# An expert stage in steps of eight pages instead of four

**Profile.** The page is one execution under the profiler, slowest core; times in us unless marked ns, Lnnn a source line. Parts: engine busy times, 40 slices in busy tenths (PEclk is TensorE's granted clock), DMA queues, the critical chain, the costliest instruction groups (busy, mean ns, idle before and its releaser), DMA issues.

```text
span 2309.4 us, 35239 instructions
## 1 busy us (share of the span) xinstructions
PE 1521.3 (66%) x11142; PEld 793.2 (34%) x11142; DVE 1194.6 (52%) x4183; ACT 822.0 (36%) x1761; POOL 1138.7 (49%) x1190
## 2 busy tenths in 40 slices
PE   5668788887877778878865649323456565665720
PEld 2223333333333333333333436222344444444510
DVE  4758767777677776777753426152213221222262
ACT  1244444444444444444442213112233333333410
POOL 2001555556555555556554350455666665666355
PEclk9988777778787787778777569666566666676765
DMA  6586555555554555555325559556688878776752
GB/s 223 149 242 172 165 170 163 154 157 159 163 164 125 165 168 163 153 155 150 109 80 176 172 185 327 159 152 177 166 255 261 251 236 237 224 224 219 239 165 63
DMA packets 296966, 417.81 MB, mean 181 GB/s; under 512 B 46523, under 2 KB 155342, under 8 KB 296654
## 3 DMA queue, kind: packets, MB, share of 16 engines
q1 hardware_dynamic: 234062, 293.86, 43.8%
q0 software_dynamic: 32768, 67.17, 10.1%
q10 hardware_dynamic: 29952, 54.54, 6.5%
HBM read 234.24 MB, written 181.16 MB: 180 GB/s over the span
## 4 chain that ended last, share of the span: by engine, by line
PE 39%; DVE 20%; another core or an unknown queue 18%; issue 11%; ACT 4%; DMA 4%; POOL 2%; SPq 2%; ACTq 1%; POOLq 0%; DVEq 0%
DVE shelf L575 9%; PE bank L1478 6%; PE bank L715 6%; PE bank L1458 5%; PE bank L1436 4%; PE bank L565 3%; PE bank L892 2%; PE bank L459 2%; PE bank L652 2%; DVE xn L863 1%; POOL vh L1529 1%; DMA pages<-h,pos_s 1%; PE bank L664 1%; ACT prob L679 1%
## 5 line engine op out<-in xcount | busy, mean ns | idle before, releaser
L1529 POOL DMA_INDIRECT vh<-results,pos_all x512 | 496.7, 970 | 428.4 <-PE bank L1478 175.6
L789 POOL DMA_INDIRECT pages<-h,pos_s x512 | 500.1, 977 | 355.5 <-issue 126.2
L575 DVE CUSTOM_DVE_ANT_0 shelf<-bank,cb_all 128x512 bf16<-128x512 f32 (+3 forms) x1024 | 444.3, 484 | 189.6 <-PE bank L565 135.0
L679 ACT ACTIVATE prob<-bank 128x512 f32<-128x512 f32 x640 | 348.3, 595 | 412.8 <-PE bank L664 311.4
L1478 PE MATMUL bank<-prob,ke 64*128 64x128 f32 x1664 | 203.3, 380 | 343.3 <-issue 163.0
L1542 DVE TENSOR_REDUCE oT<-vh 128x128 f32<-128x1024 f32 x64 | 121.0, 1890 | 431.7 <-DMA out<-oT 333.4
L565 PE MATMUL bank<-km,qm 64*128 64x512 bf16 (+3 forms) x1024 | 214.4, 359 | 125.6 <-DVE rmax L575 84.5
L1478 PEld LDWEIGHTS bank<-prob,ke 64*128 64x128 f32 x1664 | 153.7, 256 | 404.7 <-issue 204.2
L715 PE MATMUL bank<-prob,v_ext 128*32 128x512 f32 (+3 forms) x2048 | 247.3, 565 | 1.9 <-issue 1.2
L1458 PE MATMUL bank<-qe,prob 128*64 128x128 f32 x1664 | 184.7, 359 | 84.4 <-issue 46.8
L1492 ACT ACTIVATE v_ext<-bank 128x256 f32<-128x256 f32 x360 | 121.8, 382 | 304.7 <-remote 162.4
(11 more groups left out here) (180 smaller groups left out, 1804.4 us busy)
## 6 DMA issues: line engine op xcount, KB each, us to landing
pages<-free_rows SPq DMA_DIRECT2D x52, 1024.0 KB
prob<-pages SPq DMA_DIRECT2D x208, 256.0 KB
results<-v_ext ACTq DMA_DIRECT2D x208, 256.0 KB
prob<-wexp SPq DMA_DIRECT2D x512, 96.0 KB
prob<-wpack SPq DMA_DIRECT2D x80, 256.0 KB
qm<-q_stacks SPq DMA_DIRECT2D x64, 256.0 KB
km<-k_stacks SPq DMA_DIRECT2D x64, 256.0 KB
qe<-q_stacks SPq DMA_DIRECT2D x64, 256.0 KB
```

Source lines behind the costliest of these rows:

```text
L575: last = e.tensor_tensor_reduce(out=masked[:, g % 2, c0:c0 + (i + 1) * P], in0=MX[g % 2][:, c0:c0 + (i + 1) * P], in1=mask_w[:, S - (i + 1 ...
L679: e.activation(prob[:, slot, :], ST[g % 3][:, :], ACT.Exp, scale=SCALE).then_inc(s_exa, 1)
L789: e.indirect_dma_start(out=pages, in_=h2[:, t, :], in_offset=None, out_offset=bass.IndirectOffsetOnAxis(ap=pos_s[:, t * TOPK + k:t * TOPK ...
L1529: e.indirect_dma_start(out=y8[:, i, k, :], out_offset=None, in_=results[0:ready * 4 * GRP * P, :], in_offset=bass.IndirectOffsetOnAxis(ap= ...
```

**Timings so far.**

| | before |
|---|---|
| median of 3 runs | 2323.34 us (2317.69 to 2331.51) |
| profiled execution's own time | 2311.21 us |
| its span | 2309.4 us |
| PE, DVE, ACT, POOL busy | 66%, 52%, 36%, 49% |
| moved | 417.81 MB, mean 181 GB/s |
| chain that ended last | PE 39%, DVE 20%, another core or an unknown queue 18%, issue 11% |

**Task.**

```python
h = layernorm(x) * (1 + ca) + sa
x = x + ga * attention(h)                     # 16 heads of 8, rotary, causal
h = layernorm(x) * (1 + cb) + sb
probs = sigmoid(h @ router_w.T + expert_bias)
top_w, top_idx = top_k(probs, 8)              # normalised, times 2.5
h1 = silu(einsum('th,eih->eti', h, w_gate))   # 160 experts, 64 x 128
routed = einsum('eti,ehi->th', h1 * combine.T[:, :, None], w_down)
shared = silu(h @ w_gate_shared.T) @ w_down_shared.T
out = x + gb * (routed + shared)
```

**Change tried.** A step handles two groups, eight pages. The row load and the result store of both groups are one transfer of 512 KB each. Gate products fill a whole PSUM bank, and one Silu of 512 columns takes it; down products fill two whole banks. The alternative banks of the groups above 62 are gone, and so are the second buffers of the Silu result. Transposes of the two groups go to two banks; VectorE copies the first and ScalarE the second until step 28, then ScalarE both. TensorE's order in a step becomes transposes (m), down (m - 2), gate (m - 1). Weight loads stay one or four per group; SyncE asks for a pair's when pair m - 4 is through its down product and the rows of pair m - 2 have landed.

```diff
+        NSTEP, SLOT, FIRST, SPREAD = NGRP // 2, DEEP // 2, 15, 16
         for g in range(4):
-                G = 4 * k + g
-                wait(e, s_Y, G - DEEP + 1)
-                if G >= DEEP:
-                    e.wait_ge(s_xl[(G - AHEAD) % DEEP], 16 * ((G - AHEAD) // DEEP + 1))
+                G, m = 4 * k + g, 2 * k + g // 2
+                if g % 2 == 0:
+                    wait(e, s_Y, m - SLOT + 1)
+                    if m >= SLOT:
+                        e.wait_ge(s_xl[(m - 2) % SLOT], 16 * ((m - 2) // SLOT + 1))
...
-                if G >= DEEP:
-                    rows_in(e, G)
+                if g % 2 == 1 and m >= SLOT:
+                    rows_in(e, m)
...
-            e.dma_start(x_flat[G % DEEP], b_rows(pages, G)) \
-             .then_inc(s_xl[G % DEEP], 16)
+            e.dma_start(x_two[m % SLOT].rearrange("p (g c) -> p g c", g=2), b_rows(pages, m)).then_inc(s_xl[m % SLOT], 16)
...
             def tr(e):
-                wait(e, s_XT, G - 1)
+                wait(e, s_XD, m)
+                wait(e, s_XA, m)
+                for two in range(2):
+                    for q in range(GRP):
+                        last = e.transpose(TX[two]..., x_in[(2 * m + two) % DEEP][:, q, :], ident)
...
+            def silu(e, m=m - 1):
+                e.wait_ge(s_G, m + 1)
+                wait(e, s_Y, m)
+                e.activation(h_g, GT[:, :], ACT.Silu).then_inc(s_H, 1)
+
+            def down(e, m=m - 2):
+                e.wait_ge(s_H, m + 1)
+                wait(e, s_YD, m)
+                wait(e, s_YA, m)
...
+            if m < NSTEP:
+                even, odd = (lambda e: xt(e, 0, s_XD)), (lambda e: xt(e, 1, s_XA))
+                steps.append({"pe": tr, "dve": even, "act": odd} if m < SWITCH else
+                             {"pe": tr, "act": lambda e: [even(e), odd(e)]})
+            if 0 <= m - 2 < NSTEP:
+                steps.append({"pe": down, "dve": even_y, "act": odd_y} if m - 2 < SWITCH else
+                             {"pe": down, "act": lambda e: [even_y(e), odd_y(e)]})
+            if 0 <= m - 1 < NSTEP:
+                steps.append({"pe": gate, "act": silu})
+            if 0 <= m - 2 < NSTEP:
+                steps.append({"act": lambda e: y_store(e, m - 2)})
```

More of the change, by code:

```diff
@@ L52 @@
 AHEAD = 4
-SWITCH = 56
+SWITCH = 28
 PUTS = 64
@@ L1280, in build @@
         x_in = [x_.rearrange("p (q c) -> p q c", q=GRP) for x_ in x_flat]
-        x_T = [qe[:, i, :, :].rearrange("p h t -> p (h t)").bitcast(F32) for i in range(2)]
-        h_g = [ke[:, 0, i, :].bitcast(F32) for i in range(2)]
-        y_sb = v_ext[:, :, :, :].rearrange("p t h d -> p (t h d)").rearrange("p (g j d) -> p g j d", g=4, j=GRP)
+        x_two = [arena[:, BASE[m // 2] + HALFD * GRP * WROW + m % 2 * 2 * GRP * D:][:, 0:2 * GRP * D] for m in range(DEEP // 2)]
+        x_T = [qe[:, :, :, :].rearrange("p c h t -> p (c h t)").bitcast(F32),
+               shelf[:, 0:4, :].rearrange("p a t -> p (a t)").bitcast(F32)]
+        h_g = ke[:, 0, :, :].rearrange("p a t -> p (a t)").bitcast(F32)
+        y_sb = v_ext[:, :, :, :].rearrange("p t h d -> p (t h d)").rearrange("p (r j d) -> p r j d", r=2, j=2 * GRP)
         y8 = vh[:, :, :].rearrange("p n t -> p (n t)").rearrange("p (i k d) -> p i k d", i=TILES, k=TOPK)
@@ L1286, in build @@
         s_wl = [sem(f"s_wl{g}") for g in range(DEEP)]
-        s_xl = [sem(f"s_xl{g}") for g in range(DEEP)]
-        s_ys = [sem(f"s_ys{g}") for g in range(4)]
-        s_T, s_XT, s_G, s_H, s_Y, s_YD, s_YA = (sem(n) for n in ("s_T", "s_XT", "s_G", "s_H", "s_Y", "s_YD", "s_YA"))
+        s_xl = [sem(f"s_xl{m}") for m in range(DEEP // 2)]
+        s_ys = [sem(f"s_ys{r}") for r in range(2)]
+        s_T, s_XD, s_XA, s_G, s_H, s_Y, s_YD, s_YA = (sem(n) for n in ("s_T", "s_XD", "s_XA", "s_G", "s_H", "s_Y", "s_YD", "s_YA"))
         LAST = NB - 1
@@ L1352, in table_in, with b_rows @@
              .then_inc(s_tab[k], 16)
[L1355 to L1369, removed]
+        TX, GT, YP = bank[0:2], bank[2], bank[3:5]
+        NSTEP, SLOT, FIRST, SPREAD = NGRP // 2, DEEP // 2, 15, 16
+        def b_rows(d, m):
+            return d[bass.ds(m * 2 * GRP * P, 2 * GRP * P), :].rearrange("(g p q) d -> p g (q d)", g=2, q=GRP)
         def entry(G):
@@ L1409, in b_load @@
                          .then_inc(s_wl[G % DEEP], 16)
-                if G >= DEEP:
-                    rows_in(e, G)
-        def rows_in(e, G):
-            wait(e, s_T, G - DEEP + 1)
-            if G == NGRP1:
-                e.wait_ge(s_scat, 16 * NT * TOPK * NB)
-            e.dma_start(x_flat[G % DEEP], b_rows(pages, G)) \
-             .then_inc(s_xl[G % DEEP], 16)
[L1420 to L1424, removed]
@@ L1426, in b_step, with rows_in, y_store @@
-        def b_step(G):
-            pe, dve, act = [], [], []
+                if g % 2 == 1 and m >= SLOT:
+                    rows_in(e, m)
+        def rows_in(e, m):
+            wait(e, s_T, m - SLOT + 1)
+            if 2 * m == NGRP1:
+                e.wait_ge(s_scat, 16 * NT * TOPK * NB)
+            e.dma_start(x_two[m % SLOT].rearrange("p (g c) -> p g c", g=2), b_rows(pages, m)).then_inc(s_xl[m % SLOT], 16)
+        def y_store(e, m):
+            e.wait_ge(s_YD, m + 1)
+            e.wait_ge(s_YA, m + 1)
+            e.dma_start(b_rows(results, m), y_sb[:, m % 2, :, :].rearrange("p (g j) d -> p g (j d)", g=2)) \
+             .then_inc(s_ys[m % 2], 16)
@@ L1430, in tr, with b_step @@
+        def b_step(m):
             def tr(e):
-                e.wait_ge(s_xl[G % DEEP], 16 * (G // DEEP + 1))
-                if G == 0:
+                e.wait_ge(s_xl[m % SLOT], 16 * (m // SLOT + 1))
+                if m == 0:
                     e.wait_ge(s_mxd, NB * 4 * UNITS)
-                wait(e, s_XT, G - 1)
-                for q in range(GRP):
-                    last = e.transpose(TX[G % 2][:, :].rearrange("d (p q) -> d q p", q=GRP)[:, q, :],
-                                       x_in[G % DEEP][:, q, :], ident)
@@ L1438, in tr @@
-                last.then_inc(s_T, 1)
[L1440 to L1444, removed]
-                else:
[L1446 to L1460, removed]
-                last.then_inc(s_G, 1)
@@ L1463, in silu @@
[L1463 to L1480, removed]
-                last.then_inc(s_Y, 1)
@@ L1483, in y_out @@
[L1483 to L1488, removed]
+                wait(e, s_XD, m)
+                wait(e, s_XA, m)
+                for two in range(2):
+                    for q in range(GRP):
+                        last = e.transpose(TX[two][:, :].rearrange("d (p q) -> d q p", q=GRP)[:, q, :],
+                                           x_in[(2 * m + two) % DEEP][:, q, :], ident)
@@ new lines, in tr, with xt @@
+                last.then_inc(s_T, 1)
+            def xt(e, two, s_mine):
+                e.wait_ge(s_T, m + 1)
+                wait(e, s_G, m - 1)
+                if m == 1:
+                    e.wait_ge(s_tabd[0], TABDONE[0])
+                dst = x_T[m % 2][:, two * GRP * P:(two + 1) * GRP * P]
+                if two == 0 and m < SWITCH:
+                    e.tensor_copy(dst, TX[two][:, :]).then_inc(s_mine, 1)
+                else:
+                    wait(e, s_mine, m)
+                    e.activation(dst, TX[two][:, :], ACT.Identity).then_inc(s_mine, 1)
@@ new lines, in gate @@
+            def gate(e, m=m - 1):
+                e.wait_ge(s_XD, m + 1)
+                e.wait_ge(s_XA, m + 1)
+                wait(e, s_H, m)
+                for two in range(2):
+                    G = 2 * m + two
+                    e.wait_ge(s_wl[G % DEEP], weights_in(G))
+                    for j in range(GRP):
+                        half, at = 64 * (j % 2), two * GRP // 2 + j // 2
+                        last = e.matmul(GT[half:half + 64, at * P:(at + 1) * P], w_gate(G, j),
+                                        x_T[m % 2][:, (two * GRP + j) * P:(two * GRP + j + 1) * P],
+                                        start=True, stop=True)
+                last.then_inc(s_G, 1)
@@ new lines, in silu @@
+            def silu(e, m=m - 1):
[6 more added lines that the diff above has]
+                wait(e, s_YA, m)
+                for two in range(2):
+                    for j in range(GRP):
+                        half, at = 64 * (j % 2), two * GRP // 2 + j // 2
+                        last = e.matmul(YP[j % 2][:, at * D:(at + 1) * D], h_g[half:half + 64, at * P:(at + 1) * P],
+                                        w_down(2 * m + two, j), start=True, stop=True)
+                last.then_inc(s_Y, 1)
@@ L1489, in y_out @@
+            def y_out(e, par, s_mine, m=m - 2):
+                e.wait_ge(s_Y, m + 1)
+                wait(e, s_ys[m % 2], 16 * (m // 2))
+                dst = y_sb[:, m % 2, par::2, :]
+                src = YP[par][:, :].rearrange("p (j d) -> p j d", d=D)
+                if par == 0 and m < SWITCH:
                     e.tensor_copy(dst, src).then_inc(s_mine, 1)
                 else:
```

(39 more changed lines are left out.)

**Predicted.** The prediction took transfers, not arithmetic, to bound the expert stage, the only part left behind about 1400 us. Its terms summed as 2323 - 10 + 7 - 6, about 2314 us, range 2265 to 2362.

**After the run.** Slower: a run takes 1.9% more time than it did.

The changed kernel took 2359.85 us (median of 10 runs, 2346.62 to 2374.5) against 2315.19 us (10 runs, 2305.18 to 2331.51) for the kernel before in the same set: a ratio of 1.0187, 95% interval 1.0151 to 1.0224. It is slower, by about 1.9%. All ratios here are of executions in the fast state alone, so they can differ by up to 0.3% from the quotient of the medians beside them. The profiled execution spans 2354.8 us, 45.4 us more than before.

The account below looks back on a forecast made before the run.

Parts of the forecast that it names:

- Transfers set the pace, not arithmetic: Expert stage behind about 1400 us: TensorE busy 61%, transfer engines 74 to 83%, so transfers set the pace.
- ScalarE's and VectorE's larger instructions gain nothing: Expert stage: time saved by fewer, larger instructions is no gain, since neither engine ends the waits.
- SyncE's fewer row issues, -10 us: Behind 1500 us: about 72 fewer row issues, at most 30 us, a third credited because transfer queues are full.
- A pair's coarser look-ahead and transposes ahead of the down products, +3 and +4 us: Expert stage: fewer transfers under way, older results wait for new rows; +3 and +4 us where packed loads already waited.
- Drain of one 4.7 us group: At the kernel's end: the pipeline drains in pairs, about one 4.7 us group more.
- VectorE's copies in the merged part, -6 us: First thirty groups beside attention: part of VectorE's copies go to ScalarE, -6 us.
- The strongest way to the slow side: Packed groups: coarser look-ahead starves them; should their 186 us of waits grow by a quarter, time ends near 2360 us.

**Why the prediction was wrong.**

The changed kernel was 1.87% slower (1.0151 to 1.0224). The forecast was 2314 us, slightly faster; 2359.85 us were measured, which lies inside the forecast's range.

The main cause: steps of two groups cut the look-ahead of the loads from six steps to two, and with the transposes put first in a step this closes a loop, in which each row load is asked for only after a down product that itself waits, behind the transposes, for an earlier row load. Where no gathers run the pace fell with it from 2.42 to 2.98 us a group (groups 28 to 48). TensorE's idle time ahead of the transposes until rows landed went from 3.3 to 189.8 us; about half of that lies where it cost nothing.

The runs show it from both sides. With the transposes put last alone the ratio to the kernel before fell to 1.0027 (0.9992 to 1.0062), with the row loads alone put ahead of the weights and of the wait for the down product to 1.0093, with both to 0.9968 and 2.35 us a group. In the kernel before, transposes first alone cost nothing (1.0019). Transposes first with the look-ahead cut to two steps of one group cost 3.6% (1.0311 to 1.0414), with the same 184 us of waits for rows; that cut is harsher than the changed kernel's, so it shows the pattern and not the size. So neither the order nor the larger step does it alone.

Where the loss lies in the profiled execution: 16.5 us between group 28 and the first gather, 12.3 us behind it, and 16.6 us ahead of group 28, which is transposed just after the last scatter. The transposes put last regained 1.6%, about 37 us at this length, which is more than the 29 us behind group 28; so they seem to have taken some of the 16.6 us too. What the rest of them is stays open. Between 1384 and 1400 us the granted clock stood at 0.51, the lower of its two levels (1.2 GHz), in the changed kernel, where TensorE had been busy for only 9.69 of the 34 us before; in the kernel before it stood at 1.00.

Point by point:

- Transfers set the pace, not arithmetic, and ScalarE's and VectorE's larger instructions gain nothing: the second half held. ScalarE was busy 29 us less, without a gain that could be seen. The first half was read from a stretch in which the gathers run, and there the pace stayed at 84 groups in 400 us in both kernels; what sets it was not tried. It does not hold so for the stretch that decided: from 1380 to 1439 us the kernel before had TensorE busy for 55.72 of 59 us, beside a transfer share of 0.96.
- SyncE's fewer row issues, -10 us: not seen. Undisturbed, eight weight issues and one row issue took 5.5 us for a pair (5.07 + 0.42), where two groups before had taken 4.6 us. With the loop opened at both ends, by both edits, all gains of the change together come to 0.3% (7 us), and they may be nothing, since the interval reaches 1.0004.
- A pair's coarser look-ahead and transposes ahead of the down products, +3 and +4 us: this is the step that failed. Both mechanisms were named, but they were added as two small delays, and sized by SyncE's waits of the kernel before. They do not add: the order alone gave 1.0019 and the larger step with the old order 1.0027, both within the noise, and together they make a loop, which has to be timed as a whole. In one round, 5.1 us of weight issues, 5.3 from the row issue to its use and 2.6 of transposes and down product, with 0.2 between, were 13.2 us for two pairs, 3.3 us a group. Opening the loop at both ends moved the ratio from 1.019 to 0.997, about 50 us at this length.
- Drain of one 4.7 us group: not seen apart from the rest. GpSimd's wait for the last pages was 9.3 us longer (35.3 and 44.6 us), with the groups ahead of it (192 to 202) at 4.0 us each against 2.2 us; the loop was closed there too.
- VectorE's copies in the merged part, -6 us: not seen. The last scatter ended 7 us later. Running the three stages of each pair as one piece in that part gave 1.0194, so the order of the merge is not the main cost; what those 7 us are was not tried.
- The strongest way to the slow side, the packed groups starve and their 186 us of waits grow by a quarter, 2360 us: the figure was met almost exactly, and that was luck. SyncE's waits at the packed groups grew by 34 us (186.4 to 220.7 us), those at the weights by table entry threefold (35.7 to 105.1 us), and neither is the loss: SyncE's waits were a sign, and the loss came where no gathers ran. That the measured time lies inside the range rests on this same figure.

A part of the forecast rested on the average: 4.7 us a group with the gathers running hid that the kernel before sprints, at 2.4 us a group before the first gather (groups 28 to 48) and at 2.2 us near the end (groups 192 to 202). There the shorter look-ahead cost time; at 4.7 us a group it did not.

**What to carry to other kernels.**

When a step is made larger with the same buffers, count the look-ahead again in steps: with three stages in flight, eight buffers of one group leave five free and eight buffers taken in pairs leave one pair. Then walk the ring from "buffer freed" to "buffer used" through every queue on the way, add up what stands on it, and compare the sum with the fastest stretch of the kernel, not with its mean. In the order of a step, put work that waits for a new load behind the work that frees a buffer: here that alone took the ratio from 1.019 to 1.003.

**What the runs showed of the hardware.**

While the gathers ran, both kernels kept to 4.7 us a group, although in the kernel before most rows lay ready some 15 to 25 us ahead of their use, and in the changed one about half of them by 0.5 us or less (worked out from landings and starts in the traces). What sets that pace was not tried. One thing seen there was not expected. From the timeline of the changed kernel:

```profile
1830.66 2.08 PE L1471 MATMUL bank<-prob,ke 64*128 64x128 f32 x16
...
1832.67 1.39 PE L1454 MATMUL bank<-shelf,prob 128*64 128x128 f32 x16
...
1836.27 1.09 ACT L1484 ACTIVATE v_ext<-bank 128x512 f32<-128x512 f32 x2 [4.41 <-remote]
1836.40 1.90 SPq L1401 DMA_DIRECT2D prob<-wexp  x4
1836.50 0.94 POOL L1521 DMA_INDIRECT vh<-results,pos_all  x1 [1.74 <-remote]
```

By the records the down product (L1471) ended at 1832.74 us, but ScalarE, SyncE and GpSimd went on only at 1836.27, 1836.40 and 1836.50 us. The one thing that all three wait for in the program is the end of a down product, so its real end was most likely some 3.5 us later. Where no gathers run the waiters start within 0.1 us of the recorded end (1444.83 and 1444.88 in the same kernel). It also means that "remote" is not always a transfer, as it was read ahead of the prediction: here it stands for a product of TensorE on the same core. The Trainium skill (Perfetto Trace Analysis, Per-engine timelines) says that TensorE's ends are estimated from the size of the instruction and that the semaphore is sent only when PSUM has acknowledged the bytes; the 3.5 us here agree with an estimate that is too early, and what delays the real end was not found.
